# Mixer and expert layer on one core: large loads moved behind the first row loads, two evacuations one state later, one add later in a state

### What does this kernel compute?

```python
x = x + mixer(layernorm(x))
x = x + experts(layernorm(x))

def mixer(inputs):                        # per batch row
    x, z = split(inputs @ W_in)
    x = silu(causal_conv4(x) + conv_b)
    dt_in, Bm, Cm = split(x @ W_x, [256, 272])
    dt = softplus(dt_in @ W_dt + b_dt)
    # for each of 512 channels i and 16 states s, along the 2048 tokens t:
    #   h[t] = exp(dt[t,i] * A[i,s]) * h[t-1] + dt[t,i] * B[t,s] * x[t,i]
    #   y[t,i] = sum_s h[t,i,s] * C[t,s] + x[t,i]
    return (y * silu(z)) @ W_out
```

### Which lines change?

In SyncE's program, the loads of x_in and x_res no longer stand before a chunk's row loads: x_res follows the rows of state 0, x_in those of state 3. In ScalarE's program the copies dti0 and dti1 move from the end of states 8 and 9 to the slot before the third decay of states 9 and 10. In VectorE's program a state with three tiles to add now has them after its scans 1, 2 and 3 in place of 0, 1 and 3.

```diff
         EVAC_A = [[], ["uT0", "uT1"], [], ["xi0"],
                   ["xi1"], ["xi2"], ["xi3"], [],
-                  ["z0", "bc"], [], ["ct"], ["dt1"],
+                  ["z0", "bc"], ["dti0"], ["dti1", "ct"], ["dt1"],
                   ["dt3"], ["z1"], ["rt1"], []]
         EVAC_B = [[], [], ["yT2", "yT3"], ["out0"],
                   ["out1"], ["out2"], ["out3"], [],
-                  ["dti0"], ["dti1"], ["dt0"], ["dt2"],
+                  [], [], ["dt0"], ["dt2"],
                   ["xhT1"], ["z2"], ["z3"], ["xnT0", "xnT1"]]
...
-                        if ahead and q + 2 > 0:
-
-                            evacuated(sp, q - 1, "xnT1")
-                            sp.dma_start(x_in[:], x_rows[row_of(q + 2)]).then_inc(x_loaded, 16)
-                        if post:
-
-
-                            sp.wait_ge(x1_stored, q * 16)
-                            sp.dma_start(x_res[:], x_rows[row_of(p)]).then_inc(xres_loaded, 16)
                         if units:
                             sp.wait_ge(b_stored, (q + 1) * 16)
                         for s in range(NS):
...
+                            if post and s == 0:
+
+                                sp.wait_ge(x1_stored, q * 16)
+                                sp.dma_start(x_res[:], x_rows[row_of(p)]).then_inc(xres_loaded, 16)
+                            if ahead and q + 2 > 0 and s == 3:
+
+                                evacuated(sp, q - 1, "xnT1")
+                                sp.dma_start(x_in[:], x_rows[row_of(q + 2)]).then_inc(x_loaded, 16)
...
                                 if units:
                                     scan(s, i)
-                                if i == 0 and len(adds) > VT:
-                                    add_state(*adds.pop(0))
-                                if i in (1, 3) and adds:
+                                if (i in (1, 3) or i == 2 and len(adds) == VT) and adds:
                                     add_state(*adds.pop(0))
```

### What does the profiler show before the change?

The page is one execution under the profiler, slowest core; times in us unless marked ns, Lnnn a source line. Parts: engine busy times, 40 slices in busy tenths (PEclk is TensorE's granted clock), DMA queues, the critical chain, the costliest instruction groups (busy, mean ns, idle before and its releaser), DMA issues. The chain is left out here.

```text
span 1395.2 us, 15727 instructions
## 1 busy us (share of the span) xinstructions
PE 980.4 (70%) x5193; PEld 682.4 (49%) x5193; DVE 1159.1 (83%) x1518; ACT 778.7 (56%) x1372; POOL 1048.6 (75%) x580
## 2 busy tenths in 40 slices
PE   4836857775877497748865777877666633799996
PEld 1324435443644363435434444644544513599995
DVE  3068879996998799969988999999999458799995
ACT  3545545674557356735764675567555220388884
POOL 1288779887988798878969889989998110378884
PEclk9968877996899699969986997999676655999998
DMA  3031221212121212131212131112122060367762
GB/s 111 2 91 55 53 60 57 67 60 73 57 72 44 84 58 72 34 94 57 74 64 67 52 102 49 58 61 90 55 74 69 16 257 0 93 223 252 250 194 33
DMA packets 72902, 116.30 MB, mean 83 GB/s; under 512 B 11723, under 2 KB 50293, under 8 KB 68597
## 3 DMA queue, kind: packets, MB, share of 16 engines
q1 hardware_dynamic: 65396, 106.38, 23.4%
q0 software_dynamic: 7168, 8.66, 3.3%
q10 hardware_dynamic: 256, 0.26, 0.1%
HBM read 101.64 MB, written 13.37 MB: 82 GB/s over the span
## 5 line engine op out<-in xcount | busy, mean ns | idle before, releaser
L894 DVE TENSOR_TENSOR_SCAN h<-dx,carry,db 128x512 f32<-128x512 f32 x512 | 637.3, 1269 | 138.0 <-POOL db L462 95.0
L462 POOL TENSOR_TENSOR db<-du,bb 128x2048 f32<-128x2048 f32 x128 | 580.4, 4535 | 55.2 <-DMA bb<-b_scratch 54.4
L634 ACT ACTIVATE dx<-dt,a_sb 128x512 f32<-128x512 f32 x512 | 346.6, 688 | 321.2 <-DVE h L894 320.6
L725 PE MATMUL hT<-ident,h 128*128 128x128 f32 x1280 | 230.7, 324 | 255.4 <-DVE h L894 152.8
L725 PEld LDWEIGHTS hT<-ident,h 128*128 128x128 f32 x1280 | 167.9, 163 | 347.3 <-DVE h L894 206.3
L472 POOL TENSOR_TENSOR h<-h,cc 128x1024 f32<-128x1024 f32 (+1 forms) x128 | 232.9, 1820 | 30.0 <-ACT carry L628 29.9
L851 DVE SCALAR_TENSOR_TENSOR y<-hT,c_tok,y 128x512 f32<-128x512 f32 x296 | 214.3, 726 | 0.1
L743 PE MATMUL acc<-ident,h 128*128 128x128 f32 x768 | 124.9, 307 | 43.9 <-POOL h L472 43.9
L743 PEld LDWEIGHTS acc<-ident,h 128*128 128x128 f32 x768 | 106.8, 161 | 72.9 <-POOL h L472 46.4
L818 PE MATMUL mm<-u,w_x_sb 128*128 128x512 f32 (+1 forms) x192 | 94.9, 642 | 16.0 <-ACT u L552 16.0
L1391 POOL DMA_INDIRECT xe<-xhat_dram,idx_all x32 | 42.1, 1315 | 84.1 <-POOLq L1077 69.7
(11 more groups left out here) (203 smaller groups left out, 1573.9 us busy)
## 6 DMA issues: line engine op xcount, KB each, us to landing
bb<-b_scratch SPq DMA_DIRECT2D x128, 256.0 KB, 3.5
raw<-in_L_ffn_fc_weight_dram SPq DMA_DIRECT2D x32, 1024.0 KB, 6.6
cc<-b_scratch SPq DMA_DIRECT2D x128, 128.0 KB, 3.0
x_in<-in_L_attn_inputs_dram SPq DMA_DIRECT2D x8, 512.0 KB, 3.9
x_res<-in_L_attn_inputs_dram SPq DMA_DIRECT2D x8, 512.0 KB, 5.0
out_dram<-x_res SPq DMA_DIRECT2D x8, 512.0 KB, 4.0
xhat_dram<-xhat SPq DMA_DIRECT2D x8, 512.0 KB, 4.0
b_all<-in_L_ffn_fc_bias_dram SPq DMA_DIRECT2D x1, 2048.0 KB, 20.5
```

The lines of the kernel that those rows point to most:

```text
L462: pool.tensor_tensor(db[ahead_ring(q, s)][:], du[par][:], bb[s % NBB][:].unsqueeze(1).broadcast_to([P, IB, TC]), ALU.mult).then_inc(db_rea ...
L634: act.activation(dx[i % 2][:], dt[par][:, i, :], ACT.Exp, scale=a_sb[:, i, s:s + 1]).then_inc(da_ready, 1)
L725: last = pe.transpose(hT[(n - 1) % 2][:, i * P:(i + 1) * P], h[ring(q, s)][:, i, t * P:(t + 1) * P], ident[:])
L894: dve.tensor_tensor_scan(h[ring(q, s)][:, i, :], dx[i % 2][:], db[ahead_ring(q, s)][:, i, :], carry[:, par, s, i:i + 1], ALU.mult, ALU.add ...
```

### What were the times without the change?

| what | value |
|---|---|
| median of 3 runs | 1386.91 us (1385.84 to 1394.95) |
| the profiled execution | 1396.91 us, span 1395.2 us |
| VectorE busy | 1159.1 us (83%) |
| GpSimd busy | 1048.6 us (75%) |
| TensorE matmuls busy | 980.4 us (70%) |
| ScalarE busy | 778.7 us (56%) |
| VectorE scans | 512 of 1269 ns, 637.3 us busy, 138.0 us idle before them |

### What was predicted before the run?

VectorE was taken to bound the kernel where the change acts, the scan of a chunk's first state waiting longest. Terms 46 + 8 + 6 (copies less adds) = 60 us, from 1386.9 to 1327 us, range 1318 to 1341.

### Did it help?

Slower: a run takes 1.6% more time than it did.

The changed kernel took 1412.8 us (median of 4, 1408.7 to 1414.8) beside 1389.68 us for the kernel before on the same chip: a ratio of 1.016 with a 95% interval of 1.0113 to 1.0207. It is slower by 1.6%, where 60 us of gain were forecast. The profiled execution took 1414.8 us (span 1413.1 us).

The account below looks back on a forecast made before the run.

Parts of the forecast that it names:

- The loads: At chunk starts, sending the first row load before x_in and x_res ends GpSimd's and VectorE's waits: 46 us, plus 8 in chunk 0.
- The dt_in copies: On ScalarE, one state later, they give back 1.3 us in each of seven chunks, at most 9 us.
- The adds: Moved adds give ScalarE more time before the next state, less between second and third scan: 3 us taken off.
- The strongest way to no gain that was named: GpSimd becomes the limit, saved waits turn into shorter ones in later states: near 1385 us; within 1% had chance 0.03.

### Why was the prediction wrong?

**The main cause.** The loss comes from the moved adds, and TensorE's program order carries it. The forecast was -54 us for the loads, -9 for the copies of dt_in and +3 for the moved adds, 60 us of gain in all; put in one after the other, the three measured -50.7, -5.7 and +78.8 us, a loss of 22.4 us, beside 23.1 us in the direct comparison. With the moved loads and moved copies in, putting the adds back in their old places took the kernel from 1412.8 to 1333.99 us: they cost 79 us. With the adds left late, but TensorE told to run a state's first projections ahead of the third tile's transposes, the kernel took 1323.16 us, and there putting the adds back in their old places changed the time by only 1 us (1322.27 us), within the spread of the runs. The third tile's transposes wait for the first tile's add, since two PSUM banks serve three tiles in turn. That add moved behind one more scan, and the transposes held up the projections and the sum behind them. The Trainium skill says in "PSUM — Partial Sum Buffer", section "Engine vs sequencer instructions", that matmuls start and complete in program order. The trace agrees: the third tile's transposes started at 543.71 and 553.27 us, as their waits ended, and the products behind them in the program followed at 544.55 and 553.77 us, none ahead of them.

**How one scan became so much.** In the kernel before, counted from the start of a middle state's first scan (544.46), the third tile was turned at 1.98 us, the projections ran from 2.48 to 6.08 us and the sum ended at 6.51 us. VectorE was ready for the next state at 6.76 us, by the end of its last add at 551.22:

```profile
550.50 0.72 DVE L851 SCALAR_TENSOR_TENSOR y<-hT,c_tok,y 128x512 f32<-128x512 f32 x1
```

So the old order had 0.25 us of slack. In the changed kernel (from 540.56) the third tile was turned at 3.15 us, the projections ran from 3.99 to 8.93 us and the sum ended at 9.37 us. VectorE was ready at 6.77 us and stood still for 2.79 us. Of the 2.85 us by which the projections ended later, 1.51 us is a later start and 1.34 us is that they took longer, at a granted clock of 0.72 from 545 to 549 us where it had been 1.00.

**The loads: right.** The forecast had the first row load go out before two loads of 512 KB and the wait of some 9.5 us at five chunk starts vanish, and 8 us more at the first chunk: 54 us together. The moved loads alone gave 50.7 us (1390.39 to 1339.71). At the start of chunk 3 GpSimd now goes on after 0.13 us.

**The dt_in copies: right in mechanism, and near in size.** The forecast gave them at most 9 us; they gave 5.7 us (1339.71 to 1333.99). ScalarE's wait for these products fell from 37.6 to 5.9 us, and the scans' wait for ScalarE's decays from 29.0 to 24.1 us. With loads and copies moved and the adds left alone, the kernel lay inside the forecast range of 1318 to 1341 us.

**The adds: the step that failed.** The prediction looked at the moved adds only as a shift of time between VectorE and ScalarE and took 3 us off for it; they cost 79 us. That the shift itself is small fits the 1 us, no more than the spread of the runs, that is left once the third tile is turned later. What the prediction left out is that an add also frees a PSUM bank, which TensorE waits for, and what stands behind that wait on TensorE. The row for it was in the profile of before: TensorE's wait for VectorE's add ahead of hT, 57.1 us in 46 times from 200 to 1000 us. It rose to 113.9 us in 48 (200 to 1020 us).

**The strongest way to no gain that was named** (GpSimd becomes the limit once its wait is gone) did not happen: with the loads alone 50.7 us were gained.

**The sum, per chunk.** From one chunk's first gated tile (the product of the finished y with z) to the next, chunk 3 took 133.35 us in the changed kernel and 121.51 us with the adds put back. The windows view of both (busy us and count of PE, PEld, DVE, ACT, POOL, then granted clock, DMA share and GB/s):

```profile
473.84:607.19 133.35, 94.45 (x428) 62.55 (x428) 117.25 (x139) 77.76 (x137) 112.68 (x54) 0.87 0.21 64
```

```profile
438.42:559.93 121.51, 91.27 (x428) 58.79 (x428) 116.69 (x138) 77.52 (x137) 112.49 (x54) 0.90 0.24 71
```

VectorE's work is the same within 0.6 us; what was added is waiting. Its scans waited 15.8 us in the first (9.9 for decays, 3.1 and 2.8 at two state starts that followed the end of a sum within 0.2 us) and 4.4 us in the second. All of it came in states 8 to 15, where VectorE adds three tiles: from the first scan of chunk 3, states 0 to 7 took 63.0 us in the first and 63.2 us in the second, states 8 to 15 70.4 and 58.3 us. The other chunks agree. The first gated tile of all came 11.8 us later, and the six periods behind it were 11.1 to 12.4 us longer, 81 us in all, beside the 79 us measured. Chunk 7 has the same adds, but no projections for a next chunk behind the transposes, and it grew by only 1.4 us (105.70 to 107.12). The kernel before had about the same period of chunk (131.49 us for chunk 3) with its boundary wait in it, so the new waits ate what the loads gave, and in chunk 6, where there had been no boundary wait, the period rose from 119.41 to 129.08 us.

### What carries over to other kernels?

An instruction that frees a buffer has two readers of its time: who needs its result, and who waits for the buffer. Before moving it later, follow the wait it releases and list what stands behind that wait in the other engine's program. If something urgent is behind it that doesn't need the buffer, move that ahead: here four lines in TensorE's program turned a cost of 79 us into 1 us. A change of several parts should be timed part by part, since the whole of this one hid a part worth 51 us.

### What did the runs show of the hardware?

With the new waits came a lower granted clock of TensorE. In the changed kernel it was 0.81 from 542 to 545 us, where TensorE had waited 2.47 us for an add, and 0.72 from 545 to 549 us. It was 0.51, close to the lower of its two levels (1.2 of 2.4 GHz), from 554 to 557 us, after another wait of 1.96 us. In the kernel before it was 1.00 from 542 to 562 us, where the same states ran with waits of 1.58, 1.51 and 1.18 us. In the changed kernel eight matmuls of one projection took 4.94 us and not 3.60, and four matmuls of dt took 3.31 us and not 1.88. Over the whole of chunk 3 matmul time rose by 3.2 us (91.27 to 94.45), 27% of the 11.84 us, so the clock can be a part of the loss and not its source. No run separates that part.

Over the whole execution the kernels fell in two groups: the runs above 1385 us had a mean granted clock of 0.842 to 0.862, those below 1341 us 0.863 to 0.881. Inside the groups the clock doesn't order them: 1434 us ran at 0.848 beside 1412.8 us at 0.842 to 0.845, and 1339.7 us at 0.881 beside 1323.2 us at 0.863 to 0.868.
